# Spreading the norms of a second-layer attention phase over more work units

**Trace summary.** The page is one execution under the profiler, slowest core; times in us unless marked ns, Lnnn a source line. Parts: engine busy times, 40 slices in busy tenths (PEclk is TensorE's granted clock), DMA queues, the critical chain, the costliest instruction groups (busy, mean ns, idle before and its releaser), DMA issues.

```text
span 5384.2 us, 68755 instructions
## 1 busy us (share of the span) xinstructions
PE 4420.0 (82%) x23426; PEld 2569.7 (48%) x23426; DVE 3124.3 (58%) x7197; ACT 1929.7 (36%) x4453; POOL 2108.0 (39%) x1896
## 2 busy tenths in 40 slices
PE   4788888888888884996767989898988989949896
PEld 1444444444444442774533444454444444537775
DVE  6777777777777774555734465555556465532223
ACT  0233434343443442231213444444444444421111
POOL 1000000000000001433106677777777777848785
PEclk6788988898888997998988989999999999979998
DMA  3111121111111104772031111111111111128888
GB/s 97 22 25 32 25 41 17 36 29 28 28 27 32 18 13 124 207 189 66 29 147 40 28 39 43 35 41 31 49 26 43 27 40 43 29 78 208 203 204 225
DMA packets 332117, 358.53 MB, mean 67 GB/s; under 512 B 177326, under 2 KB 257862, under 8 KB 330902
## 3 DMA queue, kind: packets, MB, share of 16 engines
q1 hardware_dynamic: 280888, 276.81, 20.0%
q0 software_dynamic: 47984, 76.34, 7.1%
q10 hardware_dynamic: 2898, 0.98, 0.1%
HBM read 212.35 MB, written 81.89 MB: 55 GB/s over the span
## 4 chain that ended last, share of the span: by engine, by line
PE 57%; DVE 25%; DMA 5%; issue 5%; POOL 3%; ACT 2%; SPq 1%; another core or an unknown queue 1%; ACTq 0%; DVEq 0%; POOLq 0%
PE PS L2152 6%; PE PS L2120 6%; PE PS L2105 5%; DVE a_mm L1266 5%; PE PS L2135 4%; PE PS L2162 4%; PE PS L915 3%; PE PS L855 3%; DMA e_xg<-hrow,e_mt 3%; PE PS L1612 2%; PE PS L2527 2%; PE PS L2123 2%; PE PS L720 2%; PE PS L859 2%; PE PS L882 2%
## 5 line engine op out<-in xcount | busy, mean ns | idle before, releaser
L2390 POOL TENSOR_SCALAR d_ef<-d_ef,d_zr 128x128 f32<-128x128 f32 (+3 forms) x1024 | 1100.5, 1091 | 202.3 <-DVE d_zr L2334 197.8
L1266 DVE TENSOR_REDUCE a_mm<-PS 128x2 f32<-128x384 f32 (+4 forms) x1152 | 688.6, 612 | 368.8 <-PE PS L859 361.0
L1020 ACT ACTIVATE a_PT<-PS 128x512 f32<-128x512 f32 x896 | 517.4, 602 | 732.9 <-PE PS L893 453.4
L1319 POOL DMA_INDIRECT list<-a_tok,slots x64 | 62.3, 973 | 1724.4 <-ACT a_PT L1020 1682.6
L2325 DVE TENSOR_REDUCE d_nm<-PS 128x2 f32<-128x768 f32 (+3 forms) x512 | 420.6, 821 | 477.0 <-PE PS L2123 475.3
L2203 ACT ACTIVATE d_ef<-PS,d_nm 128x128 f32<-128x128 f32 (+3 forms) x1024 | 528.8, 524 | 358.8 <-DVE d_zr L2334 310.4
L855 PE MATMUL PS<-a_K,a_Q 96*128 96x192 bf16 (+4 forms) x2048 | 446.2, 293 | 227.9 <-DVE a_mm L1266 171.2
L2120 PE MATMUL PS<-d_k,d_q 64*128 64x128 f32 (+3 forms) x2048 | 423.4, 491 | 97.3 <-DVE d_t L2318 65.9
L855 PEld LDWEIGHTS PS<-a_K,a_Q 80*128 80x128 bf16 (+1 forms) x2048 | 169.3, 103 | 645.6 <-DVE a_mm L1266 384.3
L2135 PE MATMUL PS<-ident,d_ef 128*128 128x128 f32 x2560 | 373.2, 281 | 58.7 <-DVE d_tf L2343 24.8
L2152 PE MATMUL PS<-d_tf,d_vt 128*64 128x512 f32 x1280 | 337.6, 661 | 66.9 <-DVE d_tf L2343 53.1
(11 more groups left out here) (344 smaller groups left out, 7947.9 us busy)
## 6 DMA issues: line engine op xcount, KB each, us to landing
e_we<-in_exp SPq DMA_DIRECT2D x79, 768.0 KB
d_q<-d_rr SPq DMA_DIRECT2D x512, 64.0 KB, 2.0
bc_big<-in_exp SPq DMA_DIRECT2D x63, 384.0 KB
d_k<-d_rr SPq DMA_DIRECT2D x256, 64.0 KB, 2.0
yrow<-bc_ob SPq DMA_DIRECT2D x63, 256.0 KB
a_Q<-scr SPq DMA_DIRECT2D x384, 32.0 KB
scr<-a_qsp SPq DMA_DIRECT2D x24, 384.0 KB, 3.0
acc<-d_zero POOLq DMA_DIRECT2D x2, 4352.0 KB, 37.4
```

The source lines that it names most:

```text
L1020: e.activation(PT[:, 4 * (n % 2) + q4, :], RS.of(("exp", n, q4))[:, :], ACT.Exp, scale=S0).then_inc(act.sem, act.mark(("exp", n, q4)))
L1266: e.tensor_reduce(mm[:, i % 2, kind, c:c + len(gs)], RP.of(("top", b, u, kind, gs[0]))[:, 0:len(gs) * n].rearrange("p (g k) -> p g k", g=l ...
L2390: e.tensor_scalar(ef[:, n % 7, r, 0:nk], ef[:, n % 7, r, 0:nk], zr[:, n % 7, r:r + 1], None, ALU.mult).then_inc(pool_.sem, pool_.mark(("p" ...
```

**Old kernel.**

| | before |
|---|---|
| time, median of 3 runs | 5380.75 us (5379.98 to 5386.23) |
| the profiled execution: time, span | 5386.02 us, 5384.2 us |
| PE (TensorE matmul) busy in the span | 4420.0 us, 82% |
| PEld (weight load) busy | 2569.7 us, 48% |
| DVE (VectorE) busy | 3124.3 us, 58% |
| ACT (ScalarE) busy | 1929.7 us, 36% |
| POOL (GpSimd) busy | 2108.0 us, 39% |
| chain that ended last, by engine | PE 57%, DVE 25%, DMA 5%, issue 5%, POOL 3% |

**Reference program.**

```python
def _rms(x, w):
    return x * jax.lax.rsqrt(jnp.mean(x * x, -1, keepdims=True) + EPS) * w
...
x0 = x
x = _layernorm(x0, axis=-1) * (1 + cb) + sb
h = _rms(x, ln_w)
q = (h @ wq).reshape(B, S, NHEADS, HEAD_DIM)
...
attn = jax.nn.softmax(scores, -1)
o = jnp.einsum('bhqk,bkhd->bqhd', attn, v).reshape(B, S, NHEADS * HEAD_DIM)
x = x + o @ wo
h = _rms(x, ff_ln_w)
logits = h @ wg
topv, topi = jax.lax.top_k(logits, TOP_K)
...
return x + moe
```

**Change tried.**

- The layer norm and the two RMS norms yield inside: the moments, each of the four row blocks of the normalisation, and each half of an RMS norm (two row blocks) are parts of their own.
- `ahead` gets 13 slots, the even `m` from 16 to 40; `behind` gets slots at 8, 9, 10, 11, 12, 13, 14, 16, 18, 19 and 20 to 35. The generators of the other engines get more `yield`s, so that roots, transposes and DMAs follow the parts.
- The residual add `xb + y` and the store of its result move behind the routing's top-k, from the slot at `m` = 10 to the one at 16. The load of the next batch's rows into the same tile `xb` moves from `m` = 24 to 16, behind that store.
- The next batch's transposes (`hT`) move from `m` = 36 to 40; the projections stay at their units. The instructions and their sizes are the same.

The diff:

```diff
--- before.py
+++ after.py
@@ -248,20 +248,27 @@
             e.activation(rs[:, 1, :], rs[:, 0, :], ACT.Sqrt).then_inc(act.sem, act.mark((kind, b)))
 
         def dve_rmsnorm(e, act, dve, b, src, w, dst, sq, name):
+
             for i in range(4):
                 chain(e, dve)
                 e.tensor_tensor(sq, src[:, i, :], src[:, i, :], ALU.mult).then_inc(dve.sem, dve.tick())
                 chain(e, dve)
                 e.tensor_reduce(rs[:, 1, i:i + 1], sq, AX, ALU.add).then_inc(dve.sem, dve.tick())
+                if i == 1:
+                    yield
             chain(e, dve)
             e.tensor_scalar(rs[:, 0, :], rs[:, 1, :], 1.0 / 256, EPS, ALU.mult, ALU.add
                             ).then_inc(dve.sem, dve.mark((name + "var", b)))
+            yield
+            yield
             e.wait_ge(act.sem, act.at((name + "root", b)))
             e.reciprocal(rs[:, 2, :], rs[:, 1, :]).then_inc(dve.sem, dve.tick())
             for i in range(4):
                 chain(e, dve)
                 e.scalar_tensor_tensor(dst[:, i, :], src[:, i, :], rs[:, 2, i:i + 1], w, ALU.mult, ALU.mult
                                        ).then_inc(dve.sem, dve.mark((name, b)))
+                if i % 2:
+                    yield
 
         def pe_columns(e, pe, dve, act, ring, name, ready, src, b):
             e.wait_ge(ready[0].sem, ready[0].at(ready[1]))
@@ -1985,9 +1992,9 @@
                         if J % 16 == 15:
                             close(J // 16)
                             behind = after(J // 16)
-                    if b < 8 and (m in (8, 10, 13, 16, 19) or 20 <= m < 36):
+                    if b < 8 and (m in (8, 9, 10, 11, 12, 13, 14, 16, 18, 19) or 20 <= m < 36):
                         next(behind, None)
-                    if b < 8 and m in (24, 28, 32, 36):
+                    if b < 8 and 16 <= m <= 40 and m % 2 == 0:
                         next(ahead, None)
                 for _ in behind:
                     pass
@@ -2008,19 +2015,23 @@
                             e.dma_start(t[:], D[n]).then_inc(c_in.sem, c_in.tick(16))
                         e.dma_start(iota[:], D["iota"][:, 0:16]).then_inc(c_in.sem, c_in.tick(16))
                         e.dma_start(tok[:], D["tok"]).then_inc(c_in.sem, c_in.mark("all", 16))
-                    for _ in range(4):
+                    for _ in range(13):
                         yield
 
                 def after(b):
+                    for _ in range(3):
+                        yield
                     if b < 7:
                         e.wait_ge(dve.sem, dve.at(("norm", b + 1)))
                     else:
                         e.wait_ge(c_o.sem, c_o.at(("x", b - 1)))
                     e.dma_start(xb[:], xout[:, 4 * b:4 * b + 4, :]).then_inc(c_x.sem, c_x.mark(("x2", b), 16))
                     yield
+                    yield
                     e.wait_ge(dve.sem, dve.at(("h2", b)))
                     e.dma_start(D["hrow"][512 * b:512 * b + 512, :].rearrange("(i p) d -> p i d", p=128), h[:]
                                 ).then_inc(c_h.sem, c_h.mark(("h", b), 16))
+                    yield
                     yield
                     e.wait_ge(dve.sem, dve.at(("xa", b)))
                     e.dma_start(xout[:, 4 * b:4 * b + 4, :], xb[:]).then_inc(c_o.sem, c_o.mark(("x", b), 16))
@@ -2055,16 +2066,16 @@
                                         ).then_inc(pe.sem, pe.mark((name, b)))
 
                 def before(b):
-                    yield
-                    yield
-                    yield
+                    for _ in range(12):
+                        yield
                     columns("hT", h, ("h", b), b)
                     if b == 0:
                         e.wait_ge(c_in.sem, c_in.at("all"))
                     yield
 
                 def after(b):
-                    yield
+                    for _ in range(5):
+                        yield
                     columns("HT", h, ("h2", b), b)
                     yield
                     p, old = S.take(dve, ("lg", b))
@@ -2168,16 +2180,24 @@
             def scalar(e):
                 def before(b):
                     yield
+                    yield
                     act_root(e, act, dve, b)
-                    yield
+                    for _ in range(7):
+                        yield
                     act_root(e, act, dve, b, "hroot", "hvar")
+                    yield
+                    yield
                     yield
                     e.wait_ge(pe.sem, pe.at(("hT", b)))
                     e.activation(hT2[:, b % 2, :, :], S.of(("hT", b)), ACT.Copy).then_inc(act.sem, act.mark(("hT", b)))
                     yield
 
                 def after(b):
+                    yield
+                    yield
                     act_root(e, act, dve, b, "h2root", "h2var")
+                    yield
+                    yield
                     yield
                     e.wait_ge(pe.sem, pe.at(("HT", b)))
                     e.activation(HT[:], S.of(("HT", b)), ACT.Copy).then_inc(act.sem, act.mark(("HT", b)))
@@ -2227,8 +2247,13 @@
                     yield
                     e.wait_ge(c_x.sem, c_x.at(("x", b)))
                     e.wait_ge(c_mb[b % 2].sem, c_mb[b % 2].at(("mod", b)))
-                    dve_layernorm(e, act, dve, b, lambda g: xb[:, g % 4, :], y2[:, b % 2, :, :], mb2[:, b % 2, :, :])
-                    yield
+                    dve_moments(e, dve, b, lambda g: xb[:, g % 4, :])
+                    yield
+                    yield
+                    for k in range(4):
+                        dve_normalise(e, act, dve, b, lambda g: xb[:, g % 4, :], y2[:, b % 2, :, :],
+                                      mb2[:, b % 2, :, :], (k,))
+                        yield
                     if b >= 2:
                         e.wait_ge(pe.sem, pe.at(("HT", b - 2)))
                         e.wait_ge(c_h.sem, c_h.at(("h", b - 2)))
@@ -2236,8 +2261,7 @@
                         e.wait_ge(pe.sem, pe.at(("hT", 0)))
                     else:
                         e.wait_ge(c_l.sem, c_l.at("lnw"))
-                    dve_rmsnorm(e, act, dve, b, y2[:, b % 2, :, :], lnw[:, 0, :], h, tmp[:], "h")
-                    yield
+                    yield from dve_rmsnorm(e, act, dve, b, y2[:, b % 2, :, :], lnw[:, 0, :], h, tmp[:], "h")
                     if b == 0:
                         e.wait_ge(c_in.sem, c_in.at("all"))
                         e.tensor_scalar(tally[:], iota[:], 4096.0, None, ALU.mult).then_inc(dve.sem, dve.tick())
@@ -2247,14 +2271,10 @@
                     y = y2[:, b % 2, :, :]
                     if b < 7:
                         e.wait_ge(pe.sem, pe.at(("hT", b + 1)))
-                    dve_rmsnorm(e, act, dve, b, y, lnw[:, 1, :], h, tmp[:], "h2")
-                    yield
+                    yield from dve_rmsnorm(e, act, dve, b, y, lnw[:, 1, :], h, tmp[:], "h2")
                     chain(e, dve)
                     e.tensor_tensor(y, y, mb2[:, b % 2, 2, :].unsqueeze(1).to_broadcast([128, 4, 256]), ALU.mult
                                     ).then_inc(dve.sem, dve.tick())
-                    e.wait_ge(c_x.sem, c_x.at(("x2", b)))
-                    chain(e, dve)
-                    e.tensor_tensor(xb[:], xb[:], y, ALU.add).then_inc(dve.sem, dve.mark(("xa", b)))
                     yield
                     e.wait_ge(pe.sem, pe.at(("lg", b)))
                     e.tensor_copy(lg[:].rearrange("p i e -> p (i e)"), S.of(("lg", b))[:, 0, 0:64]
@@ -2276,6 +2296,10 @@
                     chain(e, dve)
                     e.tensor_reduce(hot[:], one[:].rearrange("p i k e -> p i e k"), AX, ALU.max
                                     ).then_inc(dve.sem, dve.mark(("hot", b)))
+                    yield
+                    e.wait_ge(c_x.sem, c_x.at(("x2", b)))
+                    chain(e, dve)
+                    e.tensor_tensor(xb[:], xb[:], y, ALU.add).then_inc(dve.sem, dve.mark(("xa", b)))
                     yield
                     if b >= 2:
                         e.wait_ge(c_p[b % 2].sem, c_p[b % 2].at(("pair", b - 2)))
@@ -2354,7 +2378,7 @@
 
             def pool(e):
                 def after(b):
-                    for _ in range(5):
+                    for _ in range(10):
                         yield
                     e.wait_ge(dve.sem, dve.at(("pos", b)))
                     for j in range(16):
```

More of the change, by code:

```diff
@@ L2170, in before @@
                     yield
+                    yield
                     act_root(e, act, dve, b)
+                    for _ in range(7):
+                        yield
+                    act_root(e, act, dve, b, "hroot", "hvar")
                     yield
-                    act_root(e, act, dve, b, "hroot", "hvar")
+                    yield
                     yield
```

**After the run.** The kernel now needs 0.61% less time.

The changed kernel takes 5350.32 us, median of 4 runs (5346.85 to 5355.48), against 5383.06 us for the kernel before in the same comparison: a ratio of 0.9939, 95% interval 0.9923 to 0.9955. It is faster by 33 us. Forecast were 105 us less and 5276 us.

A forecast was written before the change was run, and what follows sets the result against it. TensorE was taken as the limit in attention units without norms; of 168 to 185 us winnable, 15 us a batch was counted on, 7 x 15 = 105 us less, giving 5276 us, 8 times in 10 between 5232 and 5338.

The forecast's parts named there:

- The wait for the rows: Before the moments at m = 18: next rows' load follows the store at m = 16, two transfers of about 4.1 us, perhaps 3 us waiting.
- TensorE is the limit wherever no norm stands: Attention units: from 3128 to 3166 us TensorE is busy 36.03 of 38 us at full clock.
- 17 to 19.5 us a batch: Layer norm and first RMS norm: loss of 19.5 us of 37 by work at full clock, 17 by the last batch.
- second reading of the norm's price: Last batch, no next norm: 206 us instead of 242; projections and transposes explain some 19 of 36, leaving 17 for the norm.
- priced at 7 us a batch: Second RMS norm, 3104.3 to 3128 us: work worth 16.6 of 23.7 us at full clock, a loss of 7.
- what I thought could be won, 176 us: Seven of each norm stretch: 7 x (17 to 19.5 + 7) = 168 to 185 us can be won.
- kept back 71: Held back 10 to 11 us per batch for table loads, pieces on short units and the load's wait, counting on 15.
- The strongest way to the other side: VectorE's wait at m = 18 and twelve smaller stalls with falling clock: 4 us more per batch, 5409 us; slower, chance 0.07.
- the norm's pieces would still cost on the short units: Norm pieces of 1.5 to 3 us still fall on the short units at m = 16 to 19 and 32 to 35.

**Why the prediction was wrong.**

The direction was right and the size was wrong: 105 us less were forecast, 33 came (ratio 0.9939, interval 0.9923 to 0.9955), and 5350 us lie above the stated range of 5232 to 5338. The mechanism, that a norm in one block on VectorE holds up the maximum and so TensorE, was right for the layer norm.

**Two causes held the gain back, and together they cost the attention phase more than the 72 us that were missing: a load put behind a store (37.8 us), and GpSimd, full with the routing's indirect DMAs under the norms (41.9 us).** With the add and the store moved back and the indirect DMAs left out, the phase took 1765.4 us, where the two effects taken singly give 1762. Against the kernel before, likewise without indirect DMAs (1880.1 us), the spreading is then worth 114.7 us; as it stood it was worth 38.2. The steps of the prediction that failed:

- **The wait for the rows was allowed "perhaps 3 us" a batch, and cost about 6.** The change puts the residual add and the store of `xb` at unit 16, and the next batch's loads behind it at the same unit, for the moments at unit 18. VectorE's wait itself had the size that I allowed, 3.15 us in the mean. But VectorE runs in order and cannot take the next maxima while it waits; in the batch looked at TensorE stood idle for 4.75 us in turn, and the granted clock was 0.83 in the 20 us behind it. With the add and the store put back to units 13 and 14 and nothing else changed, the kernel took 5313.87 us instead of 5350, which lies inside the stated range, and the attention phase 37.8 us less: 6.3 us for each of the six batches that have both a store and a load. Up to 1.7 of the 6.3 may be the add's new place and not the wait, since the last batch, which has no load there, gained 1.7 us too. The change won 11.8 us a batch in units 28 to 40 (56.5 to 44.8) and gave back 7.4 in units 16 to 28 (39.0 to 46.4).

- **The prediction said that TensorE is the limit wherever no norm stands, and so put GpSimd at nothing.** I took 17 to 19.5 us a batch from a stretch at a granted clock of 0.72 against one at full clock. Without the 16 indirect DMAs that the routing puts between GpSimd's scalings at units 20 to 35, that price is right: units 28 to 40 fell from 54.5 us in the kernel before to 36.8 with the norms spread, 17.7 less. With them, and with the load's wait out of the way, it was 56.5 to 44.5, 12.0 less. GpSimd needs 4.4 us for a unit of four key blocks and its indirect DMA, and was busy 41.59 of 43.9 us there. The same indirect DMAs cost 18.9 us of the phase before the change and 60.8 after: the block norms hid them, as both stretches overlapped in time. So 42 us of the gain went to GpSimd. It could be read before. The last batch has no norm ahead, and yet its units 28 to 36 take 30.3 us. This is their window in the kernel before (us; busy PE, PEld, DVE, ACT, POOL; PEclk; DMA share; GB/s):

```profile
4629.90:4660.20 30.30, 24.21 (x138) 14.53 (x137) 11.82 (x24) 13.55 (x42) 28.74 (x24) 0.89 0.06 12
```

TensorE is busy 24.21 us of it at a granted clock of 0.89, GpSimd 28.74. Without the indirect DMAs the same units of the last batch took 22.1 us. I used that batch as a second reading of the norm's price, but by the whole batch (242 less 206), from which I took off 19 us for five projections and called the rest, 17, norm. By units the norm's stretch, 28 to 40, differs by 12.1 us: the 12 that came.

- **The second RMS norm was priced at 7 us a batch and its spreading won nothing** (33.9 to 33.8 us over units 8 to 16). Batch 0, which has nothing behind it, takes 26.9 us there before the change, so the whole chain from the norm to the gate costs 7.1; but TensorE's own transposes and logits are 1.1 + 1.9 us of that, so some 4 could have been won. Some was: units 8 to 12 fell from 20.4 to 17.3 us. But units 12 to 16 rose from 13.6 to 16.5, and there VectorE's wait for the logits grew from 0.69 to 2.90 us in every batch. With the copy of the logits moved a unit later, that wait was gone and TensorE waited 1.22 us for the copy instead: units 8 to 18 took 37.8 us against 38.6. What holds the rest of this stretch stays open: the chain of norm, root, transposes, logits and top-k crosses three engines, through two PSUM slots shared with the scores, and its pieces now stand in adjoining units. Whether the two roots' table loads weigh there was not tried.

The sum closes roughly. Of the middle of what I thought could be won, 176 us, I kept back 71. The second norm took 49, GpSimd 42, the load's wait 38, and 6 went at units 40 to 44, where the transposes now stand (18.5 us instead of 17.6): 135 in all. That leaves 41, and the attention phase won 38.2.

The strongest way to the other side was the right mechanism: the wait for the rows at unit 18 did stop the pipeline in each batch, for about half of what would have been needed to make the change a loss. The forecast that the norm's pieces would still cost on the short units came true only in a small part: with the wait gone, units 16 to 28 took 39.8 us with the layer norm's pieces in them, against 39.0 before without them.

**What to carry to other kernels.**

Before a stall is priced as removable, look for a batch or a stage in which its cause is absent, and compare the same units: what the stretch costs there is the floor, and here a third engine, busy underneath, set it. Count the in-order engine's whole round (store landed, load landed, the engines behind it, the clock) when a change puts a load behind a store a unit or two ahead of its reader. Where a change has two halves, their parts can work against each other: the half that spread the norms ahead gained 67 us alone (5313.49 us against 5380.98), and the other half, with the moved add in it, gave back half of that.

**What the hardware showed.**

Some of VectorE's instructions took longer where GpSimd worked beside them, most of all beside its rotation of the projections. The groups of VectorE in the attention units, before:

```profile
L263 DVE SCALAR_TENSOR_TENSOR d_h<-d_y,rs,d_lnw 128x256 f32<-128x256 f32 x56 | 29.5, 527 | 2.0
L253 DVE TENSOR_TENSOR d_tmp<-d_y 128x256 f32<-128x256 f32 x56 | 27.9, 499 | 3.1
L255 DVE TENSOR_REDUCE rs<-d_tmp 128x1 f32<-128x256 f32 x56 | 23.5, 420 | 1.9
L238 DVE TENSOR_SCALAR d_y<-d_xb,mv,rs 128x256 f32<-128x256 f32 x28 | 12.9, 459 | 1.0
```

and after:

```profile
L268 DVE SCALAR_TENSOR_TENSOR d_h<-d_y,rs,d_lnw 128x256 f32<-128x256 f32 x56 | 38.3, 683 | 2.0
L254 DVE TENSOR_TENSOR d_tmp<-d_y 128x256 f32<-128x256 f32 x56 | 33.5, 599 | 3.4 <-PE PS L2164 0.5
L256 DVE TENSOR_REDUCE rs<-d_tmp 128x1 f32<-128x256 f32 x56 | 23.5, 420 | 1.9
L238 DVE TENSOR_SCALAR d_y<-d_xb,mv,rs 128x256 f32<-128x256 f32 x28 | 18.4, 657 | 1.0
```

The mean of the scalar-tensor-tensor rose from 527 to 683 ns and of the tensor-scalar from 459 to 657 ns, while the reduction stayed at 420 ns. What stood beside them can be read instruction by instruction. In the kernel before, 26 of the 56 scalar-tensor-tensors had no GpSimd instruction beside them and took 485 to 486 ns each. In the kernel after, only one had none (485 ns); the 31 beside GpSimd's scalings alone took 522 ns in the mean, and the 14 beside its rotation, whose instructions have two tensor inputs, 0.99 to 1.38 us. The reduction took 419 to 422 ns beside anything. Over the phase VectorE's busy time rose by 16 us, from 1039.78 to 1055.98. In units 28 to 36 that cost nothing that shows: with the indirect DMAs left out they took 22.0 us with norm pieces and 22.1 in the last batch, without.

The Trainium skill says in "GPSIMD Engine Reference", section "Key points", that GpSimd shares its SBUF interfaces with VectorE and contends with VectorE instructions that have two SBUF inputs or run in a two-port mode. The trace agrees so far as the reduction, with one input, did not change and the instruction with two tensor inputs did. Whether the tensor-scalar, with one tensor input, ran in a two-port mode nothing here shows, and no run took GpSimd's work away from beside the pieces.
